# A fused attention and feed-forward kernel: first projections between the convolution tiles, first feed-forward pairs between the last output units

### Which function is being tuned?

```python
h = grouped_conv(x, weight)  + (cond @ c_weight.T)[:, :, None] + bias   # 9 taps
q, k, v = ((int4 - 8) * scale)-weights applied to h                    # 32 q heads, 8 kv heads, head 128
a = softmax(causal(rope(q) @ rope(k).T / sqrt(128))) @ v
x = x + a @ wo                                                         # wo is (int4 - 8) * scale too
y = einsum('boi,bih->boh', agg_w(cond), x) + agg_b(cond)               # a mix of 8 kernels by a small MLP
x = x + (y @ kernel + bias + lora(y) + shared_lora(y))                 # rank 32 each
```

### What was edited?

Three parts go together. In the opening, convolution tiles 8 to 15 take three projections of step 0 each between them, in PSUM banks that leave the query banks free, and step 1's first queries go between its keys. acc is no longer cleared: x, transposed on the host, is loaded into it. At the end, the turning, mixing and multiplying of pairs 0 to 2 stands between the output units of steps 30 and 31, the residual additions are gone, and the kernel's high part moves from GpSimd to ScalarE. Loops of the last stage are written out.

```diff
 # SyncE
+            for t in range(RAW, TILES):
+                sp.wait_ge(conv_done, t - RAW + 1)
+                load_tile(t, t % RAW)
...
             swap_k(0)
             turn_k(0)
+            sp.wait_ge(conv_done, TILES)
+            load_wo(0)
+            for b in range(BLOCKS):
+                here = (slice(None), slice(None), slice(b * BLOCK, (b + 1) * BLOCK))
+                sp.dma_start(acc[:, :].rearrange("p (k n) -> p k n", k=KT)[here], a["xT"][here]).then_inc(acc_in, 16)
             swap_k(1)
 # GpSimd
-            for n in range(STEPS - 1):
+            cosine_k(1)
+            turn_k(1)
+            take_qk(1, C_K)
+            softmax_less_max(0)
+            add_k(1)
+            cosine_q(1, 0)
+            sine_q(1, 0)
+            softmax_norm(0)
+            for h in range(1, REP):
+                if h != DVE_HEAD:
+                    cosine_q(1, h)
+                sine_q(1, h)
+            take_qk(1, C_Q)
+            for n in range(1, STEPS - 1):
                 body(n)
...
+            pool.wait_ge(mix_ok, 2 * MIX - 1)
+            pool.wait_ge(scores_done, STEPS)
+            for s in range(2):
+                block_diagonal(s, s)
             rest = slice(2 * RANK, P)
...
-            nc.gpsimd.tensor_copy(hT_hi[:, 0:2048], kern).then_inc(kern_hi, 1)
...
 # ScalarE
             act.wait_ge(ratio_step, 4)
-            for kt in range(KT - 1):
-                rescale_k(0, kt)
-                rescale_v(0, kt)
-                rescale_q(0, kt)
-            take_k(0)
-            take_v(0)
...
+            for t in range(2 * RAW, TILES):
+                kt = (t - 2 * RAW) // 2
+                bias_h(t, t % 2)
...
+                hT_high(t, t % 2)
...
             act.wait_ge(rest_ok, 5)
...
-            context_hi(STEPS - 1)
+            act.wait_ge(kern_in, 16)
+            for k in range(KT):
+                sl = slice(k * 512, (k + 1) * 512)
+                nc.scalar.activation(hT_hi[:, sl], kern[:, sl], ACT.Identity).then_inc(kern_hi, 1)
...
+            copy_x1(0)
+            y_bias(0)
+            yT_high(0)
             act.wait_ge(lora_pe, 1)
             for k in range(KT):
...
             act.wait_ge(lora_sb, 2 + 2 * KT)
             inside_high(0)
+            context_hi(STEPS - 1)
 # VectorE
-            for b in range(BLOCKS):
-                clear(b)
...
-            def residual(i):
-                dve.wait_ge(xs_in, 16 * i + 16)
...
 # TensorE
-            for kt in range(KT):
-                keys(0, kt)
-                values(0, kt)
-                for h in range(REP):
-                    query(0, h, kt)
-            for kt in range(KT):
-                keys(1, kt)
+            for t in range(2 * RAW, TILES):
+                kt = (t - 2 * RAW) // 2
...
+                convolve(t // RAW, t % RAW)
...
+                if t % 2 == 0:
+                    keys(0, kt)
+                    query(0, 0, kt)
+                    query(0, 1, kt)
+                else:
+                    pe.wait_ge(hT_ok, 2 * RAW)
+                    query(0, 2, kt)
+                    query(0, 3, kt)
+                    values(0, kt)
+                turn_h(t, t % 2)
             for n in range(STEPS - 1):
                 body(n)
...
+            def first_queries():
+                for kt in range(KT):
+                    keys(1, kt)
+                    for h in (2 * (kt % 2), 2 * (kt % 2) + 1):
+                        if kt < 2:
+                            pe.wait_ge(q_out, h + 1)
+                        query(1, h, kt // 2)
+                for h in range(REP):
+                    query(1, h, 2)
+                scores(0)
+                turn_values(0)
+                for h in range(REP):
+                    query(1, h, 3)
+                pe.wait_ge(hT_ok, TILES)
...
-            out(last_block - 1, *range(4))
...
-            for part in range(8):
-                output(last_block, 2 * part)
-                output(last_block, 2 * part + 1)
-                factor_b(part // 4, part % 4)
...
+            out(last - 1, 0, 1)
+            factor_a(0)
+            out(last - 1, 2, 3)
+            turn_values(last)
+            factor_a(1)
+            out(last - 1, 4, 5)
+            turn_back(0)
+            out(last - 1, 6, 7)
+            factor_a(2)
+            out(last - 1, 8, 9)
+            mix(0)
+            out(last - 1, 10, 11)
+            transpose_y(0)
+            factor_a(3)
+            out(last - 1, 12, 13, 14, 15)
+            pe.wait_ge(yT_ok, 2)
+            context_of(last)
+            for j in range(2):
+                pe.wait_ge(out_added, PARTS * last - 1 + j)
+                for part in range(4):
+                    factor_b(j, part)
+            pe.wait_ge(ctx_ok, BPT * STEPS)
+            turn_back(1)
+            low_rank(0)
+            pe.wait_ge(kern_ok, KT)
...
+            times_kernel(0, 0)
...
+            out(last, 0, 1)
+            mix(1)
+            times_kernel(0, 1, (0, 1))
+            out(last, 2, 3)
+            times_kernel(0, 1, (2, 3))
+            out(last, 4, 5)
+            transpose_y(1)
+            low_rank_out(0)
+            out(last, 6, 7)
+            low_rank(1)
+            out(last, 8, 9)
+            turn_back(2)
+            times_kernel(1, 0)
+            out(last, 10, 11)
...
```

More of the change, by code:

```diff
@@ L99, in build @@
         probT = work[:, 7680:8192]
+        scale_inv = work[:, 7680:7680 + KV_HEADS * CHUNKS * KT].rearrange("p (c k) -> p c k", k=KT)
         cosT, sinT, limit = con[:, COS:COS + 32], con[:, SIN:SIN + 32], con[:, LIM:LIM + 32]
@@ L103, in build @@
         ident = con[:, IDN:IDN + 128]
-        h_tile = [work[:, 512 * s:512 * s + 512] for s in range(2)]
+        h_tile = [work[:, 6656 + 512 * s:7168 + 512 * s] for s in range(2)]
         o = 1024
@@ L132, in build @@
         factorB = work[0:RANK, 0:4096]
[L133 to L136, removed]
+        y_sb = [cos_k, sin_k]
+        mixbd = [work[:, 5120 + 128 * s:5248 + 128 * s] for s in range(2)]
         kern_parts = (hT_hi, hT_lo)
@@ L233, in load_wo @@
             def load_wo(g):
-                sp.dma_start(wo_land[:, :].bitcast(I32), a["wo"][g, :, :]).then_inc(wo_in, 16)
+                sp.dma_start(wo_land[:, 0:REP * HID].bitcast(I32), a["wo"][g, :, :]).then_inc(wo_in, 16)
             sp.dma_start(wo_scale[:, :], a["wo_scale"]).then_inc(wo_scale_in, 16)
             sp.dma_start(scale[:, :, :].rearrange("p c k -> p (c k)"), a["scales"]).then_inc(scale_in, 16)
[L239 to L249, removed]
+            for t in range(RAW, TILES):
+                sp.wait_ge(conv_done, t - RAW + 1)
+                load_tile(t, t % RAW)
+                if t == RAW:
+                    load(0, C_K)
+                if t < RAW + REP:
+                    load(0, C_Q + t - RAW)
+                if t == RAW + REP:
+                    load(0, C_V)
             def load_qk(g):
@@ L310, in _ @@
             sp.dma_start(kern.rearrange("p (t n) -> p t n", t=KT), a["kern"]).then_inc(kern_in, 16)
[L312 to L316, removed]
+            for i in range(TILES // 2):
                 sp.wait_ge(result, 2 * i + 2)
@@ L320, in store @@
                                  turned_tile(2 * i + s)).then_inc(stored, 16)
[L322 to L330, removed]
             sp.wait_ge(stored, 16 * TILES)
@@ L473, in outside_low @@
                                         f32(outside[0][0:RANK, :]), ALU.subtract).then_inc(outside_ok, 1)
[L475 to L486, removed]
             inside_low(0)
             outside_low(0)
-            with pool.Fori(1, TILES // 2) as i:
-                pool.wait_ge(outside_ok, i)
+            for i in range(1, TILES // 2):
                 for s in range(2):
-                    pool.wait_ge(y_done, 2 * i + s - 1)
                     block_diagonal(2 * i + s, s)
@@ L608, in body @@
                 new_wo = n and n % BLOCKS == 0
-                rescale_q(n + 1, 0)
-                rescale_q(n + 1, 1)
-                if n == 0:
-                    rescale_q(1, 2)
[L613 to L618, removed]
-                    copy_v(0)
[L620 to L627, removed]
+                if n:
+                    rescale_q(n + 1, 0)
+                    rescale_q(n + 1, 1)
+                    exps(n)
+                    if new_wo:
+                        take_wo(n, 0)
+                    rescale_q(n + 1, 2)
+                    take_q(n + 1, 0)
+                    take_q(n + 1, 1)
+                    copy_v(n)
+                    take_q(n + 1, 2)
+                    take_q(n + 1, 3)
+                    if new_wo:
+                        take_wo(n, 1)
+                else:
+                    rescale_k(1, 0)
+                    rescale_q(1, 0, (0, 1))
+                    rescale_k(1, 1)
+                    rescale_q(1, 0, (2, 3))
+                    rescale_k(1, 2)
+                    rescale_q(1, 1, (0, 1))
+                    take_k(1)
+                    rescale_q(1, 1, (2, 3))
```

(214 more changed lines are left out.)

142 lines of the change are left out of this document (41 added, 101 removed).

### Where does the old version spend its time?

The page is one execution under the profiler, slowest core; times in us unless marked ns, Lnnn a source line. Parts: engine busy times, 40 slices in busy tenths (PEclk is TensorE's granted clock), DMA queues, the critical chain, the costliest instruction groups (busy, mean ns, idle before and its releaser), DMA issues.

```text
span 936.9 us, 18237 instructions
## 1 busy us (share of the span) xinstructions
PE 894.2 (95%) x6779; PEld 681.5 (73%) x6779; DVE 656.7 (70%) x988; ACT 668.3 (71%) x1116; POOL 583.8 (62%) x476
## 2 busy tenths in 40 slices
PE   6998799999999999999999999999999998889997
PEld 2335478878887888788778878887888785557775
DVE  1644287888888888888878878788888888553332
ACT  2337768888888888888888888888888885344431
POOL 0303777788678878777887788777867676412221
PEclk9998999999999999999999999999999999999999
DMA  8871111212121213112121212121211105003222
GB/s 318 338 284 25 32 58 32 83 34 69 24 79 35 69 27 90 40 61 73 42 68 24 80 35 68 29 86 35 69 23 24 24 23 175 1 23 88 78 81 68
DMA packets 34116, 68.29 MB, mean 73 GB/s; under 512 B 4930, under 2 KB 14154, under 8 KB 30579
## 3 DMA queue, kind: packets, MB, share of 16 engines
q1 hardware_dynamic: 34034, 67.22, 23.5%
HBM read 46.23 MB, written 4.19 MB: 54 GB/s over the span
## 4 chain that ended last, share of the span: by engine, by line
PE 63%; POOL 22%; ACT 6%; issue 6%; DVE 2%; DMA 1%; SPq 0%; POOLq 0%; ACTq 0%; DVEq 0%
PE bank L1071 12%; POOL work L374 11%; PE bank L1072 11%; POOL work L364 9%; PE bank L1114 7%; PE bank L1115 7%; PE bank L1000 6%; PE bank L1044 5%; PE bank L1006 4%; PE bank L1138 4%; PE bank L1140 3%; ACT work L551 2%; PE bank L1251 1%; PE bank L1125 1%; PE bank L1215 1%
## 5 line engine op out<-in xcount | busy, mean ns | idle before, releaser
L899 DVE SCALAR_TENSOR_TENSOR acc<-bank,wo_scale,acc 128x512 f32<-128x512 f32 x512 | 370.0, 740 | 70.7 <-PE bank L1115 68.4
L1071 PE MATMUL bank<-hT_hi,w 128*128 128x512 f32 x640 | 262.5, 410 | 10.5 <-ACT bank L558 9.1
L543 ACT ACTIVATE bank<-bank,scale 128x512 f32<-128x512 f32 x384 | 237.1, 661 | 44.8 <-PE bank L1072 36.8
L1072 PE MATMUL bank<-hT_lo,w 128*128 128x512 f32 x640 | 253.1, 395 | 0.0
L1114 PE MATMUL bank<-ctx_hi,wo 128*128 128x512 f32 x512 | 205.3, 401 | 7.0 <-DVE ctx_lo L889 3.7
L1115 PE MATMUL bank<-ctx_lo,wo 128*128 128x512 f32 x512 | 200.8, 392 | 0.0
L374 POOL TENSOR_TENSOR work<-work,con 128x512 f32<-128x512 f32 x128 | 173.2, 1365 | 7.3
L1071 PEld LDWEIGHTS bank<-hT_hi,w 128*128 128x128 f32 x640 | 122.0, 191 | 53.3 <-ACT bank L558 20.2
L364 POOL TENSOR_TENSOR work<-work,con 128x512 f32<-128x512 f32 x93 | 120.2, 1292 | 51.6 <-ACT work L551 51.6
L1072 PEld LDWEIGHTS bank<-hT_lo,w 128*128 128x128 f32 x640 | 122.3, 191 | 21.8
L1114 PEld LDWEIGHTS bank<-ctx_hi,wo 128*128 128x128 f32 x512 | 96.4, 188 | 40.1 <-DVE acc L899 15.8
(11 more groups left out here) (115 smaller groups left out, 1253.4 us busy)
## 6 DMA issues: line engine op xcount, KB each, us to landing
acc<-in_x_taps SPq DMA_DIRECT2D x12, 1040.0 KB, 7.3
w<-in_qw SPq DMA_DIRECT2D x48, 256.0 KB, 4.3
wo_land<-in_wo SPq DMA_DIRECT2D x8, 1024.0 KB, 5.2
work<-plain_k SPq DMA_DIRECT2D x64, 128.0 KB, 2.3
work<-work SPq DMA_DIRECT2D x64, 128.0 KB, 2.3
work<-in_x_taps SPq DMA_DIRECT2D x4, 1040.0 KB, 5.6
work<-in_x SPq DMA_DIRECT2D x8, 512.0 KB, 3.6
out_x<-acc SPq DMA_DIRECT2D x16, 256.0 KB, 2.7
```

Source lines behind the costliest of these rows:

```text
L543: nc.scalar.activation(q_bank[h][:, :], q_bank[h][:, :], ACT.Copy, scale=scale_of(n // BLOCKS, C_Q + h, kt)).then_inc(q_scaled, 1)
L899: nc.vector.scalar_tensor_tensor(out=at, in0=(s_bank, v_bank)[k % 2][:, :], scalar=wo_scale[:, bass.ds(g * PARTS + KT * h + k, 1)], in1=at ...
L1071: nc.tensor.matmul(dst[:, :], at, hi, start=kt == 0, stop=False, skip_group_check=kt > 0)
L1072: return nc.tensor.matmul(dst[:, :], at, lo, start=False, stop=True, skip_group_check=kt > 0)
```

### How long did it take before?

| | before |
|---|---|
| median of 3 runs | 939.16 us |
| the profiled execution, its own time | 938.76 us |
| its span in the trace | 936.9 us |
| granted TensorE clock, mean | 0.986 |
| TensorE matmuls busy | 894.2 us, 95% |
| VectorE busy | 656.7 us, 70% |
| ScalarE busy | 668.3 us, 71% |
| GpSimd busy | 583.8 us, 62% |

### What did the forecast say?

The prediction took TensorE to bound both ends, with idle time to fill: 939.2 us less 5.5 in the opening and 5 at the end gave 928.7 us; it predicted 928.5 us, range 920 to 936 us.

### Did it help?

New time over old: 0.9875, so faster.

| | before | after |
|---|---|---|
| median | 938.45 us (4 runs) | 926.71 us (4 runs, 925.68 to 927.17) |
| ratio, after to before | | 0.9875, 95% interval 0.9858 to 0.9891 |
| the profiled execution, its own time | 938.76 us | 925.68 us |
| its span | 936.9 us | 923.9 us |
| TensorE matmuls busy | 894.2 us | 885.2 us |

What follows compares the result with a forecast made beforehand.

Steps and rivals of the forecast that it cites:

- The end: After step 31's scores: of 9.4 us of TensorE waits and idle time, factor_b and the last output units win 5 us.
- The hold-up of the first mix: End: the first pair's copies wait on ScalarE behind the kernel's high parts, so mix(0) can delay output units; no separate size.
- Residual additions said to bring nothing: End: the dropped additions on VectorE lie beside a TensorE that is 99% busy, so they bring nothing.
- The opening: Before step 1's scores: interleaved projections fill 9.4 us of idle time and waits; 5.5 us kept.
- the right conflict: Opening: 5 MB of loads, 13 us, precede the key swap GpSimd needs, so not all 9.4 us return.
- The way to the slower side: Both ends: late key swap makes scores(1) 4 us later, last context costs 3 us net: about 946 us; slower 0.06.

### Why the total was right, and both of its halves were off

The time was forecast at 928.5 us, from 5.5 us gained in the opening and 5 us at the end; it came to 926.71 us. The total fell well within the range of 920 to 936 us, but by luck: two errors cancelled.

**The main cause of the gain is the order of the work at the end.** The kernel with the end changed and the opening's schedule as before (the loads of wo and x behind the swap of step 1's keys) took 926.41 us, 11.75 us under the kernel before, and with the whole change it is 926.71 us. With the opening changed and the end in its old order it took 937.26 us against 938.16. So the opening's half, as submitted, brings nothing that the times resolve: 0.3 us the wrong way beside the new end, 0.9 us the right way beside the old one. The traces are kinder to it: in three executions with that opening step 1's scores came 1.3 to 2.9 us earlier than before.

**The end: mechanism right, size too small.** The prediction listed 9.4 us of idle time (3.25 us for the last context, 1.96 us before the first mix, 1.41 us before the first low-rank product, 2.75 us from 790 to 800 us) and took 5 us of it. The traces show 9.8 us between step 31's scores and the last instruction (150.0 against 140.2 us). They fall into three parts. Up to the mix of the fourth pair (pair 3), 6.2 us are idle time, which fell from 10.7 to 4.45 us: the waits for the last context and before the first low-rank product are gone, those between the output units are mostly gone, and the first mix still waits, now 2.27 us. A further 2.8 us are busy time, 70.1 against 67.3 us, at the same mean granted clock of 0.98; the prediction counted only gaps that the trace prints as waits. Part may be short waits shown as busy time (in the old order a pair of output matmuls often began 0.65 us after the one ahead of it, 0.46 us elsewhere), but no run split this. The last 0.8 us lie behind that mix and do not come from the order. The term that was mis-sized is thus the 5 us: of the idle time it was 1.2 us short, and 3.6 us came from where it had looked for nothing.

**The hold-up of the first mix: seen, and bought nothing back.** The prediction said that the first pair's copies stand on ScalarE behind the kernel's high part, so that the mix can hold up the output units. TensorE did wait 2.27 us there, ScalarE itself having waited 4.62 us for memsets on GpSimd, and the mix then took 3.60 us in that execution (1.96 us in others). With the kernel's high and low parts made behind the first pair's copies, the wait fell to 0.17 us, and 2.75 us of waits appeared before the second mix, because ScalarE's next copies need the kernel to be read first; the time was 927.42 us, and the end 0.9 us longer. So it is a real wait, but this way of moving it did not shorten the kernel.

**Residual additions said to bring nothing: nearly right.** With the old order of the end but without them the end took 150.55 us, against 150.0 us before. But the stretch behind pair 3's mix took 68.5 us in that kernel and in the changed one, and 69.3 us before. So they, or the shorter way by which acc is turned, or the loops written out, give up to 0.8 us. The first mix, 2.88 us long in that execution against 1.96 us, helps to hide it.

**The opening: the right conflict, priced too low.** The prediction took 9.4 us of idle time there and kept 5.5, since the key swap now stands behind 5 MB of loads, 13 us at 400 GB/s. It did: GpSimd waited 10.65 us for the swap, and step 0's softmax stands behind it in GpSimd's order. Step 1's scores came 2.84 us earlier than before. With only the swap moved ahead of the loads, the kernel took 918.99 us, 7.7 us less, and these scores came 9.4 us earlier than before (108.00 against 117.43 us). The same move beside the old opening was worth 10.8 us (937.21 to 926.41). The step that failed: the prediction charged 3.9 us for the loads, and they cost 7.7 (7.4 when each kernel is counted from its own runs of the kernel before; 1.7 us of it, in the trace, lie in the end, where the first mix happened to run at full clock).

The idle time to be won was the better half of that estimate. The interleaving alone gave 7.4 us with the loads behind the swap (926.41 to 918.99) and 10.5 us with them in front (937.21 to 926.71). The first is less than the 9.4 us by which the scores came earlier: between the scores of steps 1 and 2 that execution took 24.5 us, against 22.6 us with the old opening. So the submitted opening won 7.4 us and paid as much for the loads.

The trace shows the row behind this: a swap that landed in 2.3 us before took 11.6 us. The Trainium skill, in "DMA: Bandwidth & Descriptors", section "Queues, rings and completion order", says that on each DMA engine descriptors are consumed in ring order; the trace agrees, as the two transfers of 128 KB that SyncE issued behind 5 MB landed only some 12 us later. The same page advises, under "Rules for kernel authors", to issue a transfer early and wait for it late. Here it was the early issue of wo and x that cost the time, and x, 4 of the 5 MB, is first used only in step 1. Even behind the swap the loads still held up the next small transfer, the turned keys (9.9 us to land against 2.2), and with them step 1's scores by 1.0 us; no run issued them later still.

That interleaving pays at both ends fits the Trainium skill's "Perfetto Trace Analysis", section "Optimization Strategy", where a kernel whose busiest engine changes over time "may be improved by interleaving those regimes". The runs bear it out: 10.55 us at the end, 7.4 to 10.5 us in the opening, where the loads took it back.

**The way to the slower side** was the swap pushed so far back that step 1's scores come 4 us later, and a last context that costs 3 us more. The first is what happens without the interleaving: with the old opening and the loads in front these scores came at 125.91 us, 8.5 us late, and all but 0.95 us of the end's gain was eaten (937.21 against 938.16 us). The interleaving is what kept the change from it. The last context, made behind both factors' copies on ScalarE, cost no wait at all, since 7.13 us of factor_b's products stood in front of the wait for it.

### What carries over to other kernels?

Before a large load is placed, look at which small transfers on the same queue come next, and at what waits for them: here 5 MB in front of a swap of two times 128 KB cost 7 to 11 us, enough to eat another change's gain. When a stage is bound by TensorE with waits between short dependent steps, work from the neighbouring stage can fill them: here 6.2 us of 10.7 us of idle time, and 2.8 us that the trace had shown as busy. Sum all of TensorE's idle time over the stretch, not just the largest waits. Price the two halves of a double change apart, since a right sum does not show that either was understood.

### What did the runs show of the hardware beyond what was expected?

Whether a short wait has this price differs from execution to execution of the same code. Behind a wait of 2.3 us the first mix took 3.60 us in the changed kernel, 3.63 and 2.80 us in the two with the old opening, and 1.96 us with only the key swap moved; all four have the same end. In the 5 us around it the granted clock was 0.66 in the first three and 1.00 in the last. Where it took 1.96 us the end took 138.5 us, and 140.2 us in the three others.
